# Moving queue positions in a software-pipelined attention and spiking-FFN block: V's split, the m_rows transfer, the low halves, LayerNorm 1 and the w_fc split

## What was changed

A quarter is one step of the list that every engine walks. The second and third step of V's split (`v_r2`, `v_b`, `v_c`) come one quarter later. The DMA that puts `m_rows` under Q is issued by SyncE, at the head of a quarter, and not by ScalarE after its copy. GpSimd's low half of the exponentials stands ahead of the maximum's split in a quarter and not behind it. LayerNorm 1 (statistics, deviation, normalising, transposes) begins two quarters earlier, and the four slices of w_fc are split eight quarters earlier. The setting of ones in K's third buffer waits for `v_r2` of the first group where it waited for `v_c`.

```diff
@@ -91,7 +91,7 @@
     T_S1, T_MAX, T_MSPLIT, T_MT = -8, -7, -4, -3
     T_ST, T_PLO, T_PV, T_OEV, T_OT, T_OP = 0, 1, 2, 6, 7, 8
 
-    T_NORM1, T_CTX, T_XT = -20, -17, -18
+    T_NORM1, T_CTX, T_XT = -22, -17, -20
     T_QK = [-13, -14]
     T_V, T_XB = -10, -1
     T_DEV2, T_NORM2, T_XT2 = 13, 14, 16
@@ -100,9 +100,9 @@
     T_Y, T_LIF, T_FIN = 27, [29, 30, 31, 32, 33], 34
 
 
-    T_STATS1, T_DEV1, T_ONES, T_WO = [-17, -11, -10, -9], [-15, -8], [-10, -6], -2
+    T_STATS1, T_DEV1, T_ONES, T_WO = [-19, -11, -10, -9], [-17, -8], [-10, -6], -2
     STATS1 = [(GB, 2 * GB), (2 * GB, B // 2), (B // 2, B - GB), (B - GB, B)]
-    T_FC = 4
+    T_FC = -4
 
     PLO_DVE = (0, 2)
 
@@ -276,6 +276,13 @@
             load_x(B // 2, B, x_in[2])
 
             for u in QUARTERS:
+                n = batch_at(u, T_MT)
+                if n is not None:
+
+                    sp.wait_ge(mcopy_done, n + 1)
+                    g, k = divmod(n, GB)
+                    sp.dma_start(Q[ROWS:ROWS_M, g % QKB, :, S * k:S * (k + 1)], m_rows[:, n % 2, :])\
+                      .then_inc(mrow_in, 16)
                 for kind in range(KINDS):
 
                     g = group_at(u, T_QK[kind] + 2)
@@ -363,6 +370,12 @@
             pool.wait_ge(aggr1_done, GB)
             deviation(0, 0, GB, dev1_done)
             for u in QUARTERS:
+                i = quarter_at(u, T_PLO)
+                if i is not None and not plo_on_dve(i):
+
+                    pool.wait_ge(exp_done, i + 1)
+                    nc.gpsimd.tensor_tensor(prob_lo[:, i % PB, :], prob[:, i % PB, :], prob_hi[:, i % PB, :],
+                                            ALU.subtract).then_inc(plo_pool_done, 1)
                 n = batch_at(u, T_MSPLIT)
                 if n is not None:
 
@@ -376,12 +389,6 @@
                     msplit_tick(nc.gpsimd.tensor_scalar(m_parts[:, 1, :], m_rest[:, :], 1.0, None, ALU.mult))
                     nc.gpsimd.tensor_tensor(m_parts[:, 2, :], m_rest[:, :], m_parts[:, 1, :],
                                             ALU.subtract).then_inc(msplit_done, 1)
-                i = quarter_at(u, T_PLO)
-                if i is not None and not plo_on_dve(i):
-
-                    pool.wait_ge(exp_done, i + 1)
-                    nc.gpsimd.tensor_tensor(prob_lo[:, i % PB, :], prob[:, i % PB, :], prob_hi[:, i % PB, :],
-                                            ALU.subtract).then_inc(plo_pool_done, 1)
                 g = group_at(u, T_CTX + 1)
                 if g is not None:
                     pool.wait_ge(ctx_hi_done, g + 1)
@@ -390,13 +397,13 @@
                         pool.wait_ge(v_done, g)
                     nc.gpsimd.tensor_tensor(ctx_lo[:, :, :], ctx_raw[:, :, :], ctx_hi[:, :, :].bitcast(F32),
                                             ALU.subtract).then_inc(ctx_lo_done, 1)
-                g = group_at(u, T_V + 2)
+                g = group_at(u, T_V + 3)
                 if g is not None:
 
                     pool.wait_ge(v_a, g + 1)
                     rest = v_rest[:, :, :].rearrange("p k (h d) -> p k h d", h=H)
                     nc.gpsimd.tensor_tensor(rest, rest, V[:, g % VB, :, :, 0:DH], ALU.subtract).then_inc(v_r2, 1)
-                g = group_at(u, T_V + 4)
+                g = group_at(u, T_V + 5)
                 if g is not None:
                     pool.wait_ge(v_b, g + 1)
                     rest = v_rest[:, :, :].rearrange("p k (h d) -> p k h d", h=H)
@@ -423,7 +430,7 @@
                     ones_of_k(1, (qk_c[0], 1))
                 if u == T_ONES[1]:
 
-                    ones_of_k(2, (v_c, 1))
+                    ones_of_k(2, (v_r2, 1))
                 if u == T_DEV1[0]:
                     pool.wait_ge(aggr1_done, 2 * GB)
                     deviation(0, GB, 2 * GB, dev1_done)
@@ -494,7 +501,7 @@
                     if n:
                         act.wait_ge(o_done, n)
                     copy(att_hi[:, :, :], p_t[:, 0:D].rearrange("p (c s) -> p c s", c=C)).then_inc(ot_hi, 1)
-                g = group_at(u, T_V + 3)
+                g = group_at(u, T_V + 4)
                 if g is not None:
                     act.wait_ge(v_r2, g + 1)
                     copy(V[:, g % VB, :, :, DH:2 * DH], rest).then_inc(v_b, 1)
@@ -545,10 +552,6 @@
                     if n >= 2:
                         act.wait_ge(mrow_in, 16 * (n - 1))
                     copy(m_rows[:, n % 2, :], p_t_bf[0:PARTS * H, 0:S]).then_inc(mcopy_done, 1)
-                    act.wait_ge(mcopy_done, n + 1)
-                    g, k = divmod(n, GB)
-                    act.dma_start(Q[ROWS:ROWS_M, g % QKB, :, S * k:S * (k + 1)], m_rows[:, n % 2, :])\
-                       .then_inc(mrow_in, 16)
                 g = group_at(u, T_NORM1)
                 if g is not None:
                     act.wait_ge(dev1_done, min(g, 2) + 1)
```

## What the kernel has to compute

```python
def xattn(q, k, v, w_q, b_q, w_k, b_k, w_v, b_v, w_o, b_o):
    def proj(x, w, b):
        return (x @ w.T + b).reshape(B, S, H, D_K).transpose(0, 2, 1, 3)
    Q, K, V = proj(q, w_q, b_q), proj(k, w_k, b_k), proj(v, w_v, b_v)
    scores = jnp.einsum('bhsd,bhtd->bhst', Q, K) / jnp.sqrt(jnp.float32(D_K))
    out = jnp.einsum('bhst,bhtd->bhsd', jax.nn.softmax(scores, axis=-1), V)
    return out.transpose(0, 2, 1, 3).reshape(B, S, H * D_K) @ w_o.T + b_o

def ffn(x, W_fc, W_proj):
    h = jnp.square(jax.nn.relu(jnp.einsum('bsd,fd->bsf', x, W_fc)))
    y = jnp.einsum('bsf,df->bsd', h, W_proj)
    def step(mem, _):                       # five steps
        mem_new = 0.9 * mem + y - (mem > 1.0) * 1.0
        return mem_new, mem_new > 1.0
    _, spks = jax.lax.scan(step, zeros_like(y), None, length=5)
    return jnp.sum(spks, axis=0) / 5

x = x + xattn(layernorm(x), ctx, ctx, ...)
x = x + ffn(layernorm(x), W_fc, W_proj)
```

## The kernel as it stood

| quantity | value |
|---|---|
| three runs, median (lowest to highest) | 279.98 us (279.72 to 282.78) |
| the profiled execution's own time / span | 282.42 us / 280.6 us |
| PE busy | 244.8 us (87%) |
| DVE / ACT / POOL busy | 193.9 us (69%) / 151.3 us (54%) / 142.6 us (51%) |
| PE busy in 20 to 40, 40 to 60, 60 to 80, 80 to 100 us | 14.77, 14.49, 15.75, 16.18 of 20.00 us each |
| PE busy in 100 to 120, 120 to 140, 140 to 160, 160 to 180 us | 19.88, 19.86, 19.29, 19.46 of 20.00 us each |
| granted clock of TensorE, as a share, in 40 to 60, 60 to 80, 80 to 100 us | 0.83, 0.68, 0.89 |
| granted clock from 120 to 260 us | 1.00 |

### Profiler output for the unedited kernel

The page is one execution under the profiler, slowest core; times in us unless marked ns, Lnnn a source line. Parts: engine busy times, 40 slices in busy tenths (PEclk is TensorE's granted clock), DMA queues, the critical chain, the costliest instruction groups (busy, mean ns, idle before and its releaser), DMA issues.

```text
span 280.6 us, 6337 instructions
## 1 busy us (share of the span) xinstructions
PE 244.8 (87%) x2424; PEld 225.3 (80%) x2424; DVE 193.9 (69%) x353; ACT 151.3 (54%) x297; POOL 142.6 (51%) x215
## 2 busy tenths in 40 slices
PE   6586958759687979999999999999989999999990
PEld 6485847658586979999989898899879889999980
DVE  2793455687657857585989698969887876654505
ACT  3642445662546465767485747565654655445430
POOL 7459564659175917573937474656637523112000
PEclk9979786987759979999999999999999999999996
DMA  6999441251322134113401440135010010010111
GB/s 196 322 225 354 124 134 61 76 135 37 95 67 69 41 96 107 29 40 96 134 1 55 118 127 9 49 87 136 2 39 4 0 41 1 2 37 2 37 37 37
DMA packets 23949, 22.88 MB, mean 82 GB/s; under 512 B 2928, under 2 KB 23664, under 8 KB 23920
## 3 DMA queue, kind: packets, MB, share of 16 engines
q1 hardware_dynamic: 23104, 22.29, 27.8%
q10 hardware_dynamic: 816, 0.20, 0.3%
HBM read 7.60 MB, written 2.10 MB: 35 GB/s over the span
## 4 chain that ended last, share of the span: by engine, by line
PE 54%; DVE 22%; issue 6%; POOL 5%; DMA 4%; SPq 4%; ACT 3%; ACTq 1%; DVEq 0%; POOLq 0%
PE p_y L812 14%; PE p_mm L742 5%; DVE row_max L650 5%; PE p_s L887 4%; PE p_g L742 4%; PE p_mm L744 4%; PE p_mm L743 4%; PE p_g L743 4%; PE p_g L744 4%; SPq L298 4%; PE p_st L776 3%; DVE spikes L610 3%; DMA Q<-parts 3%; DVE prob L701 2%; DVE qk_rest L675 2%
## 5 line engine op out<-in xcount | busy, mean ns | idle before, releaser
L650 DVE TENSOR_REDUCE row_max<-p_s 128x4 f32<-128x512 f32 x64 | 43.7, 683 | 34.7 <-PE p_s L887 34.6
L812 PE MATMUL p_y<-w_proj_raw,h_act 128*128 128x256 f32 x256 | 61.6, 384 | 0.0
L462 ACT ACTIVATE prob<-p_st 128x512 f32<-128x512 f32 x64 | 38.1, 596 | 28.4 <-PE p_st L776 23.6
L812 PEld LDWEIGHTS p_y<-w_proj_raw,h_act 128*128 128x128 f32 x256 | 46.2, 190 | 5.0
L742 PE MATMUL p_g<-x_hi,w_fc_hi 128*128 128x256 f32 x128 | 39.7, 310 | 0.0
L373 POOL TENSOR_SCALAR m_rest<-row_max 128x16 f32<-128x16 f32 x16 | 4.1, 254 | 69.1 <-DVE row_max L650 69.1
L383 POOL TENSOR_TENSOR prob<-prob 128x512 f16<-128x512 f32 x32 | 36.1, 1127 | 5.9 <-ACT prob L462 5.9
L743 PE MATMUL p_g<-x_lo,w_fc_hi 128*128 128x256 f32 x128 | 36.4, 284 | 0.0
L744 PE MATMUL p_g<-x_hi,w_fc_lo 128*128 128x256 f32 x128 | 36.3, 284 | 0.0
L887 PE MATMUL p_s<-K,Q 96*128 96x128 bf16 x256 | 28.0, 238 | 5.3 <-DMA Q<-parts 3.4
L509 ACT ACTIVATE h_act<-p_g 128x512 f32<-128x512 f32 x32 | 19.1, 595 | 21.5 <-PE p_g L744 20.9
(11 more groups left out here) (103 smaller groups left out, 606.6 us busy)
## 6 DMA issues: line engine op xcount, KB each, us to landing
K<-parts SPq DMA_DIRECT2D x48, 128.0 KB, 2.4
Q<-parts SPq DMA_DIRECT2D x48, 128.0 KB, 2.4
ctx_raw<-ctx_t SPq DMA_DIRECT2D x8, 256.0 KB, 2.7
out<-X SPq DMA_DIRECT2D x8, 256.0 KB, 2.1
X<-x SPq DMA_DIRECT2D x1, 1024.0 KB, 8.9
w_fc_raw<-wfc_t SPq DMA_DIRECT2D x1, 1024.0 KB, 6.6
w_proj_raw<-wproj_t SPq DMA_DIRECT2D x1, 1024.0 KB, 9.9
X<-x SPq DMA_DIRECT2D x1, 768.0 KB, 6.6
```

The source lines that it names most:

```text
L462: nc.scalar.activation(prob[:, i % PB, :], p_st[:, :], ACT.Exp, scale=SCALE).then_inc(exp_done, 1)
L650: nc.vector.tensor_reduce(row_max[:, n % 3, HQ * q:HQ * (q + 1)], p_s[:, :, :], AX.X, ALU.max).then_inc(max_done, 1)
L812: last = nc.tensor.matmul(p_y[:, k, :], h_act[:, buf, j, toks], W_raw["proj"][:, 2 * i + j, :], start=2 * i + j == 0 and k == 0, stop=2 * ...
```

## Forecast, written ahead of the run

TensorE was taken as nearly full from about 100 us and idle for some 19 us from 20 to 100 us, where the change acts. Gains of 2 + 3 less 1, about 4 us, gave 276.0 us, range 271.5 to 280.3.

## Measured

The kernel now needs 1.6% more time.

The changed kernel takes 283.75 us (median; 283.39 to 285.12), the kernel before 280.12 us beside it. The ratio is 1.0161, with a 95% interval of 1.0107 to 1.0214: it is slower. The ratios of this document are worked out from the fast runs alone, so they differ from the quotients of the medians beside them. The profiled execution took 283.89 us, its span is 282.1 us.

A forecast was written before the change was run, and what follows sets the result against it.

The forecast's parts named there:

- The change acts from 20 to 100 us: From 20 to 100 us TensorE idles some 19 us, so the change acts there; after that at most 1 us.
- V's steps a quarter later: Chain from 65 to 71 us: v_rest, 1.60 us, no longer holds up ScalarE's copy of m_rows; recurs at 94 to 97 us.
- gains of 2 us: Early w_fc split and LayerNorm 1 leave the chain between 52 and 60 us: 3.8 us together, counted as 2 us.
- 3 us (V's steps, m_rows): At 65 to 71 us v_rest and ScalarE's 0.73 us issue go, about 2.3 us; with 94 to 97 us, counted 3 us.
- SyncE's cost of 1 us: SyncE issues each m_rows transfer behind K's stacking and ahead of Q's, delaying Q's stacking: 1 us added.
- the long wait that was feared: SyncE stands 6.62 us in two K issues, m_rows goes late, early groups' transposed scores wait: 283 us.
- TensorE's other work follows close behind: At 65 to 71 and 94 to 97 us, the reason to count only 3 us for both places.

The follow-up runs named there:

- run 19: Not a label but a count: the kernel before, unchanged, was run 19 times on one chip, and took 276.1 to 282.5 us.

## Afterwards

### Why the prediction was wrong

The prediction was 276.0 us, about 4 us faster; the kernel became 1.6% slower by the ratio (1.1% to 2.1%), with medians of 283.75 against 280.12 us. The main cause is the order of GpSimd's queue in the first 13 us. The early LayerNorm 1 put the deviation step of group 1 (`rstd` and `shift` from mean and variance) ahead of the low half of the first context (ctx_lo). GpSimd then stood idle for 4.75 us waiting for VectorE's statistics, ctx_lo started at 12.81 us and not at 6.39 us, and the first K projection waited 5.4 us for it. After that wait TensorE was granted a clock of 0.50, the 1.2 GHz level, and took 5.5 us for the first projections of K and Q, where it had taken 3.4 us at 1.00, the 2.4 GHz level. Moving that one step alone in the kernel before made it 2.5% slower (284.29 us; 7.0 us by the ratio); moving it back in the changed kernel brought 278.37 us, a ratio of 1.0009 to the kernel before.

- **"The change acts from 20 to 100 us": this step failed.** The prediction looked for the early LayerNorm 1 only in the chain between 52 and 60 us, where it took out 1.08 us, and put its effect on the first 20 us at nothing without a reason. It did not walk through GpSimd's queue at the start. There the diff says that the step's start of -17 comes before the -16 of ctx_lo, and the timeline of the kernel before says that the step's wait for VectorE ends at about 11 us. The loss arises at the start: VectorE's first row maximum of the scores is 6.19 us late, at 29.94 us, and the fifth 9.45 us, at 41.52 us.
- **V's steps a quarter later: a new blocker was missed.** The prediction had GpSimd's v_rest, 1.60 us, leave the path of m_rows between 65 and 71 us. With both deviation steps behind what they had passed, the chain of waits from 50 to 100 us holds no v_rest of GpSimd, as forecast. At the first group, though, v_rest also moved behind the deviation step of groups 2 to 7, whose power alone takes 2.29 us. ScalarE's copy of V then waits 5.9 us with K's finished projection behind it. With group 1's step put back, moving this step behind v_rest too cut the wait to 2.54 us and brought the fifth row maximum from 35.76 to 33.02 us; how much of that reaches the end, the times don't settle (ratios of 1.0009 and 0.9950 with overlapping intervals).
- **The gains of 2 us (w_fc's early split, early LayerNorm 1) and 3 us (V's steps, m_rows): a gain is there, the sum was too large.** TensorE's wait for xt_lo fell from 5.2 to 2.1 us. Without the early LayerNorm 1 the rest of the change was 0.93% faster (0.55% to 1.31%), 2.6 us. With it, and with both deviation steps in their old places in the queue, it was 0.5% faster (0.01% to 1.0%), 1.4 us. So in place of the 4 us stand 1.4 to 2.6 us, and LayerNorm 1's share of it was nothing measurable. Part of the w_fc split is paid again, as the prediction said: without the early LayerNorm 1 its low halves stand in the chain for 2.57 us between 35 and 42 us. How the 2.6 us are shared among the four parts (V's steps, m_rows, the low halves, w_fc) stays open, so that each did what was forecast of it is not shown.
- **SyncE's cost of 1 us stands in the trace at one place; the long wait that was feared does not.** The chain passes through the m_rows transfer once, 0.86 us at 44.18 us, on its way to Q's stacking, which starts 0.96 us earlier with the transfer on ScalarE. The prediction also feared that m_rows would be queued behind K's stacking, with 283 us as the strongest way to a slower time. That the time came close to that figure is chance, for it came by another way: with the transfer back on ScalarE the kernel took 285.66 us, a ratio of 1.0239, no better than the changed kernel. In the changed kernel's trace SyncE starts the transfers looked at, at 44.18 and 64.64 us, 0.02 to 0.03 us after the copy ends; its issues for K had ended just before, by 0.01 us at the first.
- **"TensorE's other work follows close behind", the reason to count a gain less: it does not lessen this delay.** With that one step early in the kernel before, the late start was 6.2 us and the loss at the end 7.0 us (5.7 to 8.3). In the first 15 us nothing stands in for the wait: TensorE did nothing from 8.80 to 14.20 us, with the first K projection next in its order.

The Trainium skill, Perfetto Trace Analysis, section Per-engine timelines, says that ScalarE, VectorE and GpSimd take their instructions strictly in order. This case's traces agree for GpSimd: ctx_lo, whose input was ready at 4.91 us in the changed kernel, stood behind a step for which GpSimd was idle for 4.75 us. The Trainium skill, Trainium Kernel Development and Optimization, section Key Constraints, says that transfers issued from several engines share the same 16 DMA engines, so that only the time of issuing is saved. The traces agree as far as the issuing goes: most m_rows issues took about 0.73 us on ScalarE and 0.75 us on SyncE, and moving them back gave no gain. No run here shows how the 16 engines are shared.

### What to carry to other kernels

When a step is moved to an earlier place in an in-order queue, list what it passes, and for the first group ask when the step's own input is ready: a waiting step blocks ready work. Here the delay of the first projection reached the end whole, while the same lead gave nothing measurable later. The start constants of GpSimd, sorted with their waits, show from the diff what each moved step passes; how long the step then waits is read from the timeline of the kernel before, where the step could begin at 11.03 us and ctx_lo began at 6.39 us.

### What the runs showed of the hardware

- After an idle stretch of 5.4 us (8.80 to 14.20 us in the changed kernel) TensorE was granted a clock of 0.50 from 14.20 to 19.70 us. In the kernel before, without that stretch, it was granted 1.00 from 8.40 to 11.80 us. The same 24 products took 5.5 and 3.4 us.
- GpSimd's power on 128x2 took 0.72 us, on 128x12 it took 2.29 us, so some 1.6 us for ten more columns. The whole deviation step of groups 2 to 7 holds the queue for over 3 us (29.93 to 33.15 us in the changed kernel), about as much as V's v_rest (1.15 us) and the setting of ones (1.80 us) together.
- The kernel before, run 19 times on one chip, spread from 276.1 to 282.5 us. The granted clock of TensorE differs between the profiled executions: from 60 to 80 us it was 0.68 in the kernel before and 0.91 in the changed one, with TensorE busy for 15.75 us in both. The row maxima of the two traces approach each other after 52 us (the difference falls from 10.2 to 2.8 us between 52 and 107 us). The clock may have a part in that, so it is no measure of what the change gives back; the timed runs are.
